# A graph layer's residual stream: its normalized rows written to PSUM by banks, and more edge rows gathered ahead

**Profile.** One profiled execution on the slowest core, in us unless ns is written; L12 is line 12 of the kernel. 1 busy time (PEld: TensorE's weight loads), 2 busy tenths in 40 slices (PEclk: granted clock), 3 DMA queues, 4 the chain that ended last, 5 costly groups with the idle time before them and its releaser, 6 DMA issues.

```text
span 1521.9 us, 20192 instructions
## 1 busy us (share of the span) xinstructions
PE 1423.4 (94%) x6107; PEld 914.1 (60%) x6107; DVE 1188.3 (78%) x3281; ACT 950.3 (62%) x1865; POOL 1050.9 (69%) x804
## 2 busy tenths in 40 slices
PE   7788999999999999999999999999679999999994
PEld 2225666666666666666666666666447766666663
DVE  8998999999999999999999999998325554454452
ACT  0005888888888878888888888888424444443331
POOL 5002677777777777777777777776528878888886
PEclk9989999999999999999999999999879999999997
DMA  9994899989998989899899998997547877777775
GB/s 312 341 308 148 267 272 278 281 275 276 270 277 271 271 276 277 271 276 278 271 275 278 281 276 269 279 272 227 108 117 137 137 131 140 140 139 139 140 110 58
DMA packets 143788, 348.09 MB, mean 229 GB/s; under 512 B 20960, under 2 KB 105920, under 8 KB 118592
## 3 DMA queue, kind: packets, MB, share of 16 engines
q1 hardware_dynamic: 71552, 268.78, 52.8%
q0 software_dynamic: 72128, 78.02, 30.7%
HBM read 163.21 MB, written 183.53 MB: 228 GB/s over the span
## 4 chain that ended last, share of the span: by engine, by line
PE 41%; POOL 18%; DVE 15%; issue 11%; ACT 9%; DMA 5%; SPq 0%; DVEq 0%; POOLq 0%; ACTq 0%
POOL out_rows L404 17%; PE ps_u L590 11%; PE ps_h L602 11%; PE ps_f L622 10%; ACT hs L441 6%; DVE hs L920 4%; DMA xs<-in_x 4%; PE ps_a L634 3%; DVE high_hot L799 3%; ACT h_t L490 3%; DVE low_hot L798 2%; PE ps_u L593 2%; DVE soft L944 2%; PE ps_a L610 2%; DVE stats L745 1%
## 5 line engine op out<-in xcount | busy, mean ns | idle before, releaser
L377 POOL DMA_INDIRECT segment_sums<-row_now,add_idx x196 | 318.7, 1626 | 154.8 <-DMA segment_sums<-row_now,add_idx 75.5
L441 ACT ACTIVATE hs<-xs,shift,rstd 128x256 f32<-128x256 f32 x784 | 404.5, 590 | 0.0
L404 POOL DMA_INDIRECT out_rows<-xg,out_idx x196 | 315.6, 1610 | 92.1 <-issue 64.2
L367 POOL DMA_INDIRECT look_now<-slot_table,look_idx x196 | 216.1, 1102 | 155.4 <-DMA slot_table<-slots_i 96.0
L590 PE MATMUL ps_u<-xs,ident 128*128 128x512 f32 x588 | 281.5, 601 | 2.2 <-DVE hs L920 2.2
L745 DVE BATCH_NORM_STATS2 stats<-xs 128x6 f32<-128x256 f32 x784 | 265.0, 411 | 7.2 <-DMA xs<-in_x 7.1
L359 POOL DMA_INDIRECT xg<-in_x,dst_i x196 | 194.6, 993 | 59.6 <-issue 56.2
L920 DVE TENSOR_TENSOR hs<-hs,ps_u 128x1024 f32<-128x1024 f32 x147 | 179.0, 1218 | 56.7 <-PE ps_u L593 42.5
L602 PE MATMUL ps_h<-w_in_s,h_t 128*128 128x256 f32 x784 | 183.9, 388 | 19.9 <-ACT h_t L490 19.9
L991 DVE TENSOR_SCALAR xs<-xs 128x1024 f32<-128x1024 f32 x49 | 36.2, 739 | 189.8 <-ACT xs L512 189.8
L622 PE MATMUL ps_f<-wf_s,soft 128*128 128x256 f32 x784 | 182.3, 386 | 0.0
(11 more groups left out here) (131 smaller groups left out, 2137.6 us busy)
## 6 DMA issues: line engine op xcount, KB each, us to landing
xs<-in_x SPq DMA_DIRECT2D x98, 1024.0 KB, 7.8
out_rows<-hs SPq DMA_DIRECT2D x98, 1024.0 KB, 5.1
segment_sums<-zeros SPq DMA_DIRECT2D x5, 5280.0 KB, 38.7
row_now<-segment_sums SPq DMA_DIRECT2D x49, 528.0 KB, 3.9
attr<-in_attr_t SPq DMA_DIRECT2D x49, 128.0 KB, 8.8
xg<-in_x,dst_i POOLq DMA_INDIRECT x196, 3.3
look_now<-slot_table,look_idx POOLq DMA_INDIRECT x196
segment_sums<-row_now,add_idx POOLq DMA_INDIRECT x196
```

The source lines that it names most:

```text
L367: pool.indirect_dma_start(look_now[:, q % 4, j:j + 1], None, table[:, :], at(look_idx[:, c:c + 1])).then_inc(looked[q % 4], 16)
L377: pool.indirect_dma_start(sums[:, :], at(add_idx[:, q % RN, j:j + 1]), row_now[:, q % RN, j], None, compute_op=ALU.add).then_inc(added, 16)
L404: pool.indirect_dma_start(out[:, :], at(out_idx[:, q % 4, j:j + 1]), f_out_rows[:, q % 4, j], None, compute_op=ALU.add).then_inc(out_added ...
L441: ins = act.activation(hs[:, g % HS, a], xs[:, g % XS, a], ACT.Relu, bias=shift[:, q % 2, c:c + 1], scale=rstd[:, q % 2, c:c + 1])
```

**Timings so far.**

| what | value |
|---|---|
| time, median of 3 runs | 1524.5 us (1523.18 to 1525.46) |
| the profiled execution | 1523.66 us, span 1521.9 us |
| TensorE matmul busy | 1423.4 us (94% of the span) |
| VectorE busy | 1188.3 us (78%) |
| GpSimd busy | 1050.9 us (69%) |
| ScalarE busy | 950.3 us (62%) |
| DMA, mean | 229 GB/s |

**Task.**

```python
def reference(x, src, dst, edge_attr_64, edge_weight1, W_in2f, Wf1, bf1, Wf2, bf2, Wo1, bo1, Wo2, bo2):
    h = jnp.maximum(_layernorm(x, axis=-1), 0.0)
    # idx_i = src, idx_j = dst
    Wij = (ssp(edge_attr_64 @ Wf1 + bf1) @ Wf2 + bf2) * edge_weight1
    m = jax.ops.segment_sum((h @ W_in2f)[dst] * Wij, src, num_segments=100000)
    m = ssp(m @ Wo1 + bo1) @ Wo2 + bo2          # ssp(v) = softplus(v) - log 2
    return x + (h + m)
```

**Change tried.** The stream's path through PSUM is turned round. ScalarE now writes the normalized rows straight into a bank of `ps_u`, in parts of two tiles (512 columns, one bank, eight parts to a quad, the two banks in turn). TensorE then adds only the lone row on top, with one bf16 matmul for each part; the f32 copies of `x` through the identity are gone. VectorE adds the bank and `x` from SBUF into `hs`, one add of 512 columns for each part; the fourth half group no longer has a path of its own. A bank's next part waits until VectorE has read the last one. All three engines' orders within a quad are rewritten around the eight parts, the kept rows of a quad are written one quad earlier, and the statistics of the stream come in halves of a group. The ring of gathered rows grows from 4 to 14 quads: the first 56 gathers are issued ahead of the lookup table, and the other 140 are spread over the first 44 quads. The three bf16 parts of the `lone_parts` constant now lie in the first three rows, without their copy 32 rows further down.

```diff
@@ -28,13 +28,13 @@
 OUT_ROWS = OUT_TRASH + 2 * QE
-XS, HS, XG, RN, EN = 4, 2, 4, 4, 2
+XS, HS, XG, RN, EN = 4, 2, 14, 4, 2
+GATHER_QUADS = QUADS - 5
 ONE_HOTS = 4
 EXP_CAP = 2.0 ** 60
-TENSOR_HALVES = (0, 1, 2)
 BAND = 32
@@ -303,7 +294,7 @@
                     g = 2 * q + h
-                    sp.wait_ge(half_summed, 4 * q + 2 * h + 2)
+                    sp.wait_ge(part_summed, 4 * (g + 1))
                     if g == 1:
@@ -351,13 +342,15 @@
-            def gather(q):
-                if q >= XG:
+            def gathers_by(q):
+                return XG * JT + (TILES - XG * JT) * min(q, GATHER_QUADS) // GATHER_QUADS
+
+            def gather(t):
+                q, j = t // JT, t % JT
+                if q >= XG and j == 0:
                     wait_alone(edges_normed, q - XG + 1)
-                for j in range(JT):
-                    c = q * JT + j
-                    pool.indirect_dma_start(xg[:, q % XG, j], None, x[:, :], at(dst_i[:, c:c + 1])
-                                            ).then_inc(gathered[q % XG], 16)
+                pool.indirect_dma_start(xg[:, q % XG, j], None, x[:, :], at(dst_i[:, t:t + 1])
+                                        ).then_inc(gathered[q % XG], 16)
@@ -378,8 +371,8 @@
             pool.wait_ge(weights_in[1], 16)
-            for q in range(XG):
-                gather(q)
+            for t in range(XG * JT):
+                gather(t)
             pool.wait_ge(keys_made, 1)
@@ -387,8 +380,8 @@
                 add_rows(q, 0)
-                if q + XG < QUADS:
-                    gather(q + XG)
+                for t in range(gathers_by(q), gathers_by(q + 1)):
+                    gather(t)
                 add_rows(q, 1)
@@ -422,7 +415,6 @@
             def norm_edges(q):
-                act.wait_ge(norm_ready, q + 1)
                 if q:
@@ -431,14 +423,19 @@
-            def norm_stream(q, half):
-                h, a0 = half // 2, (half % 2) * 4
-                g = 2 * q + h
-                if half % 2 == 0 and g >= HS:
-                    act.wait_ge(out_stored[g % HS], 16 * (g // HS))
-                for a in range(a0, a0 + 4):
-                    c = h * GA + a
-                    ins = act.activation(hs[:, g % HS, a], xs[:, g % XS, a], ACT.Relu,
+            def norm_stream(q, n):
+                g, k = 2 * q + n // 4, n % KC
+                part = 8 * q + n
+                if n == 0:
+                    act.wait_ge(norm_ready, q + 1)
+                if part < KC:
+                    act.wait_ge(lone_opened, 1)
+                else:
+                    act.wait_ge(part_summed, part - KC + 1)
+                for i in range(2):
+                    a = 2 * (n % 4) + i
+                    c = (n // 4) * GA + a
+                    ins = act.activation(ps_u[:, k, bass.ts(i, F)], xs[:, g % XS, a], ACT.Relu,
                                          bias=shift[:, q % 2, c:c + 1], scale=rstd[:, q % 2, c:c + 1])
@@ -460,39 +457,47 @@
-            act.wait_ge(weights_in[2], 16)
-            seed(0)
-            for q in range(QUADS):
-                if q >= 2:
-                    keep_rows(q - 2)
-                norm_edges(q)
-                norm_stream(q, 0)
-                if q:
-                    copy_proj(q - 1)
-                norm_stream(q, 1)
-
+            def first_exp(q):
                 act.wait_ge(filt1_done, q + 1)
                 ins.then_inc(exp_done, 1)
-                norm_stream(q, 2)
-
+
+            def first_log(q):
                 act.wait_ge(capped, q + 1)
                 act.activation(flat(soft[:, :, :]), flat(soft[:, :, :]), ACT.Ln, bias=1.0).then_inc(log_done, 1)
-                norm_stream(q, 3)
-
+
+            def copy_edges(q):
                 act.wait_ge(transposed, q + 1)
                 ins.then_inc(h_t_ready, 1)
+
+            act.wait_ge(weights_in[2], 16)
+            seed(0)
+            for q in range(QUADS):
+                if q:
+                    copy_proj(q - 1)
+                norm_stream(q, 0)
+                norm_stream(q, 1)
+                norm_edges(q)
+                norm_stream(q, 2)
+                norm_stream(q, 3)
+                first_exp(q)
+                norm_stream(q, 4)
+                copy_edges(q)
+                norm_stream(q, 5)
+                first_log(q)
+                norm_stream(q, 6)
                 if q + 1 < QUADS:
                     seed(q + 1)
-
-            keep_rows(QUADS - 2)
+                norm_stream(q, 7)
+                if q:
+                    keep_rows(q - 1)
             copy_proj(QUADS - 1)
@@ -579,20 +584,14 @@
-            def copy_x(q, b):
-                h, a0 = b // 2, (b % 2) * 4
-                g = 2 * q + h
-                pe.wait_ge(x_loaded[g % XS], 16 * (g // XS + 1))
-                last = [4 * n + i for n in (q - 1, q) for i in TENSOR_HALVES if 0 <= 4 * n + i < 4 * q + b]
-                if last:
-                    pe.wait_ge(half_summed, last[-1] + 1)
-                for k in range(2):
-                    pe.matmul(ps_u[:, k], ident[:, :], xs[:, g % XS, a0 + 2 * k:a0 + 2 * k + 2]
-                              .rearrange("p a f -> p (a f)"), start=True, stop=False)
-                for k in range(2):
-                    ins = pe.matmul(ps_u[:, k], all_ones[bass.ts(k, BAND), :], flat(lone_parts[bass.ts(k, BAND), :, :]),
-                                    start=False, stop=True)
-                ins.then_inc(x_copied, 1)
+            for k in range(KC):
+                ins = pe.matmul(ps_u[:, k], all_ones[:, :], flat(lone_parts[:, :, :]), start=True, stop=True)
+            ins.then_inc(lone_opened, 1)
+
+            def add_lone(q, n):
+                pe.wait_ge(stream_normed, 8 * q + n + 1)
+                pe.matmul(ps_u[:, n % KC], all_ones[:, :], flat(lone_parts[:, :, :]), start=False, stop=True,
+                          skip_group_check=True).then_inc(lone_added, 1)
@@ -644,35 +643,44 @@
-            def merge(q):
-                pe.wait_ge(covered, q + 1)
-                pe.wait_ge(msg_ready, q + 1)
+            def merge(q, w):
+                if w == 0:
+                    pe.wait_ge(covered, q + 1)
+                    pe.wait_ge(msg_ready, q + 1)
                 e, m = equal[:, q % EN], msg[:, q % 2]
                 rows = ps_f[:, :, :].rearrange("p k (a f) -> p (k a) f", f=F)
-                for w in range(2):
-                    o, j = w * PAIR_W, 2 * w
-                    pe.matmul(rows[:, j], e[:, o:o + P], m[:, j], start=True, stop=False)
-                    pe.matmul(rows[:, j], e[:, o + P:o + 2 * P], m[:, j + 1], start=False, stop=True)
-                    pe.matmul(rows[:, j + 1], e[:, o + 2 * P:o + 3 * P], m[:, j + 1], start=True, stop=True
-                              ).then_inc(merged, 1)
+                o, j = w * PAIR_W, 2 * w
+                pe.matmul(rows[:, j], e[:, o:o + P], m[:, j], start=True, stop=False)
+                pe.matmul(rows[:, j], e[:, o + P:o + 2 * P], m[:, j + 1], start=False, stop=True)
+                pe.matmul(rows[:, j + 1], e[:, o + 2 * P:o + 3 * P], m[:, j + 1], start=True, stop=True
+                          ).then_inc(merged, 1)
                     project(q - 1)
-                copy_x(q, 0)
-                if q:
+                    add_lone(q - 1, 6)
                     turn_row(q - 1)
+                    add_lone(q - 1, 7)
                     filter_2(q - 1)
+                add_lone(q, 0)
+                add_lone(q, 1)
                 filter_1(q)
-                copy_x(q, 1)
+                add_lone(q, 2)
                 turn_edges(q)
-                if q:
-                    merge(q - 1)
-                copy_x(q, 2)
+                add_lone(q, 3)
+                if q:
+                    merge(q - 1, 0)
+                add_lone(q, 4)
+                if q:
+                    merge(q - 1, 1)
+                add_lone(q, 5)
             project(QUADS - 1)
+            add_lone(QUADS - 1, 6)
             turn_row(QUADS - 1)
+            add_lone(QUADS - 1, 7)
             filter_2(QUADS - 1)
-            merge(QUADS - 1)
+            merge(QUADS - 1, 0)
+            merge(QUADS - 1, 1)
@@ -738,12 +746,12 @@
-            def stream_stats(q, h):
+            def stream_stats(q, h, half):
                 g = 2 * q + h
                 dve.wait_ge(x_loaded[g % XS], 16 * (g // XS + 1))
-                for a in range(GA):
+                for a in range(half * 4, half * 4 + 4):
                     ins = dve.bn_stats(stats[:, q % 2, h * GA + a], xs[:, g % XS, a])
-                if h == 1:
+                if h == 1 and half == 1:
                     ins.then_inc(stats_made, 1)
@@ -836,22 +845,22 @@
...
-            for n, (row, parts) in enumerate(((lone_row, lone_parts), (filt_row, filt_parts))):
+            for n, (row, parts, pick) in enumerate(((lone_row, lone_parts, ident), (filt_row, filt_parts, picks))):
```

(134 more changed lines are left out.)

**Forecast.** VectorE was to set the pace, with DMA almost full: 17.5 us of work plus 0.8 us of hand-over waits make about 18.3 us a quad, 1.3 us off 49 quads, 64 us, giving 1460 us (range 1432 to 1496).

**Effect.** The edit saved 5.2% of the run time.

The changed kernel takes 1443.88 us, the median of four runs (1437.43 to 1457.73), against 1524.25 us before: a ratio of 0.948 with a 95% interval of 0.944 to 0.953, about 80 us less. The profiled execution took 1447.58 us, its span is 1445.9 us.

The account below looks back on a forecast made before the run.

Parts of the forecast that it names:

- TensorE sets the pace before, and no longer after: Loop: TensorE, busy 293 of 300 us, bounds the 19.61 us quad; without the copies it falls to about 14.5 us.
- VectorE's own work, said to be 17.5 us a quad with eight adds at 5.4 us: Loop: VectorE's 18.2 us a quad falls to 17.5, as five adds totalling 6.1 us become eight totalling 5.4.
- Waits at the hand-over from ScalarE to TensorE to VectorE, estimated at 0.8 us a quad: Loop: passing eight parts a quad through two banks between the three engines adds 0.8 us of waits.
- VectorE as the pace, with GpSimd below it: Loop after the change: VectorE sets about 18.3 us a quad; fewer gathers in the loop keep GpSimd below it.
- The DMA engines, said to be almost full: Loop: DMA engines need 0.91 of 19.61, or 17.8 us a quad, less the gathers moved ahead of the table.
- The gathers ahead, priced at 1.3 us times 0.8 a quad on an engine that does not bind: Loop: each gather costs GpSimd 1.3 us; 0.8 of them per quad leave the loop, keeping GpSimd below VectorE.
- The last stage as before: Stage after the loop: its time stays as it is, contributing no gain.
- The setup did have room for them: Setup before the loop: assumed to have room for 40 more gathers.
- 64 were predicted: Whole loop: 1.3 us off each of 49 quads saves 64 us.

**Why the prediction came out in its range, and which steps of it missed.**

**The main cause.** A quad is one turn of the loop. Before the change two limits stood almost level at 19.5 us a quad: TensorE, which copied x into PSUM in f32, and GpSimd's queue, whose gathers ran only four quads ahead and came late for VectorE. The change lifts both, and only both together bring 80 us (1524 to 1444 us). With the f32 copies of x put back on TensorE, and all else as changed, the kernel took 1515 us. With the ring of gathered rows put back to four quads, and all else as changed, it took 1510 us. With the gathers alone put into the kernel before it took 1526 us. No run separates the engines' new order from the stream's new path.

**TensorE sets the pace before, and no longer after: right.** It was said that taking the copies out, 5.8 us of a quad's 19.61, would free TensorE, and that the gain would be far less because another engine stands close. The copies put back brought TensorE to 298.6 of 300 us busy and the quad to 19.5 us. TensorE's own load after the change was put too low, 14.5 us a quad where 15.6 were measured (509.8 of 600 us busy), which costs nothing below VectorE's 17.1.

**VectorE's own work, said to be 17.5 us a quad with eight adds at 5.4 us: right in the term by profiled lengths, 0.4 us high in the sum.** The add of 512 columns is 680 ns long in the profile, so eight come to 5.44 us; where nothing else holds it up a quad takes VectorE 17.13 us. Half of the old add of 1024 columns would be 609 ns: the split costs 2 x 680 - 1218 = 142 ns for each pair. But lengths overlap: in the median the next operation starts 598 ns after an add of 512 columns and 1131 ns after an old one, so the split costs only 2 x 598 - 1131 = 65 ns of VectorE's time for each pair, and the eight adds 4.8 us. The Trainium skill, Perfetto Trace Analysis, section Optimizing Scalar/DVE Operations, gives about 125 ns of overhead for a VectorE operation on PSUM as time of the engine, and about twice that in its profiled length. For this add, with one operand in PSUM, the trace shows about half of either, 65 and 142 ns, and the measurement decides.

**Waits at the hand-over from ScalarE to TensorE to VectorE, estimated at 0.8 us a quad: wrong.** VectorE waited 1.1 us for TensorE's banks in 600 us, 0.03 us a quad. That the new order, with edge work between the parts, hides the hand-over is likely, but no run tests it.

**VectorE as the pace, with GpSimd below it: wrong after the tenth quad.** This is the step that failed, and the total hid it: the 18.3 us a quad that was predicted is close to the 18.35 us measured in the 11th to 44th quad, but it was made of 17.5 plus hand-over waits that are not there, so that agreement is luck. What sets the pace is GpSimd's queue, whose waits the prediction put at nothing. In each quad it sends two adds, three or four gathers, two adds and four lookups, and each pair of adds waits for the last pair to land, that is, for its data to be written. Issuing alone takes 16.7 us with three gathers: four adds at 1.92 us from start to start, three gathers and four lookups at 1.28. With four gathers it takes 17.9 us, more than VectorE's 17.1. From the start of a pair's second add to its landing it is 6.1 us in the median of the 11th to 44th quad (half of the pairs lie between 5.4 and 6.6), with the DMA engines 0.95 busy, and 3.85 us at the quiet end of the loop:

```profile
1022.10 3.87 DMA segment_sums<-row_now,add_idx
...
1028.59 3.85 DMA segment_sums<-row_now,add_idx
```

Between 300 and 900 us GpSimd waited 36.2 us for such landings, and VectorE 32.0 us for the lookups behind them, 1 us a quad, which takes its 17.1 to 18.1. Two runs show that it is so: with 1.4 us of VectorE's work a quad left out the time stayed at 1444 us; with half of each load of x left out, which relieves the DMA engines alone, it fell to 1422 us, GpSimd's waits for landings to 7.9 us and the median landing to 5.0 us. In a third, with the gathers packed four to a quad, the nine quads that carry none still took 18.0 us: GpSimd then waited for landings instead. That the landing carries the whole excess isn't shown: with half loads a quad still took 17.64 us and not 17.13.

Two things stay open. The DMA engines, said to be almost full, were so, 0.95 busy and 1.00 early in the loop; but in the 2nd to 10th quad, at that 1.00, the median landing was only 4.8 us, so the busy share alone does not set it. And what tips the loop from the first pace into the second is not known. It happens around a quad with a fourth gather, the eleventh in the changed kernel and the sixth with VectorE lightened, but no run tests that.

The prediction gave GpSimd's busy time, 226 of 300 us without its issue gaps, and did not add up its cycle. For an indirect DMA that row ends early: the add shows 1.61 us, and its data lands 4.5 us after that in the median. This agrees with what the Trainium skill, Perfetto Trace Analysis, section DMA Instruction — SWDGE (GPSIMD), states: the instruction's end in the profile is the end of writing descriptors, not of moving the data.

**The gathers ahead, priced at 1.3 us times 0.8 a quad on an engine that does not bind: mis-sized.** The whole of it was thought free of effect on the sum; without it the change is worth 14 us instead of 80. With a ring of four quads VectorE waited 47.6 us in 600 us for gathers that came late. A run with the long ring but four gathers a quad took 1462 us, without any such wait: 48 us are the longer ring, 18 us the thinner spread. Of the 48, some 28 are the lead alone, from quads in which the short and the long ring both issue four gathers (19.57 us against 18.44); the rest can't be parted from the 40 gathers that leave the loop. The setup did have room for them: the first add goes out at 154.7 us, 156.0 before.

**The last stage as before: right**, 413.4 us against 413.9.

The loop saved 74.2 us where 64 were predicted. Of the 10 us between, 8 lie in the 2nd to 10th quad, which save 2.2 us each (19.72 to 17.48) instead of 1.3; the 11th to 44th save 1.3, as predicted, but not for the reason given. The rest of the way from 1460 to 1444 us is 2 us outside the loop and 4 us by which the profiled execution lies above the median.

**What to carry to other kernels.**

Before costing the relief of the busiest engine, work out the cycle of every queue beside it as issue times plus the landings that it waits for, not as busy time: a GpSimd queue at 75% busy was as much a limit here as a TensorE at 98%. Where two limits stand level, each half of a change looks almost worthless when tried alone (1526, 1515 and 1510 us), and both together bring 5%. A longer lead for gathers helps even where as many are issued (18.4 us a quad against 19.6), because it keeps the engine that uses the rows from waiting on a queue that lags.

**What was not expected of the hardware.**

The add of 128 rows of 1056 bytes into DRAM takes 3.85 us from issue to landing at the end of the loop, where nothing else of size moves (43 GB/s, the DMA engines 0.39 busy), and 6.1 us in the median of the 11th to 44th quad (291 GB/s, 0.95 busy), but 4.8 us in the 2nd to 10th (308 GB/s, 1.00 busy). ScalarE's activations of 256 columns follow each other every 0.49 us whether they write PSUM or, as before, SBUF; only the profiled length is shorter, 0.56 us against 0.59. TensorE's granted clock was 1.00 (2.4 GHz) between 300 and 900 us before the change, at 98% busy, and after it between 160 and 310 us, at 87%. Between 310 and 900 us after it, at 85% busy, it fell to 1.2 GHz for short times and was 0.97 in the mean.
